# Head scores on half of TensorE's rows, with the two parities of heads side by side

## The chip, the cores and the metric

One Trainium2 chip (trn2), all 8 NeuronCores, one launch. Every core runs the same program on its own data: cores 0 to 3 share the first batch of the input, cores 4 to 7 the second, and each core writes 256 of the 2048 output rows. No core waits for another. The metric is the device time of the slowest core, in microseconds (us), as a median over runs.

## The reference

Two layers follow each other, each of an attention branch and a feed-forward branch. What the change touches is the 16-head attention of the second layer, which exists twice: once with keys and queries after a convolution and a position projection (`_L1_attn_ref`), once plain inside `_L1_ffn_ref`. Cut to what matters:

```python
x  = x + L0_attn(xn) + L0_ffn(xn)          # first layer, 2 x 1024 x 128
xn = layernorm(x)
x  = x + L1_attn(xn) + L1_ffn(xn)          # second layer
# both halves of the second layer hold, with 16 heads of 8 columns:
scores = einsum('bhqd,bhkd->bhqk', q, k) / sqrt(8)
attn   = softmax(scores, axis=-1)
o      = einsum('bhqk,bhkd->bhqd', attn, v)
# L1_ffn then adds o @ Wo + bo, a layernorm, a router over 8 experts (top 2),
# and the sum of the gated experts gelu(h @ We1[e]) @ We2[e], and a last layernorm
```

## The kernel before, in words

**The stages.** The first layer and its feed-forward run from the start to about 160 us, the norm, keys, queries and values of the second layer to about 201 us, the head attention from 201 to 306 us, and the experts to the end. The change touches the head attention and, by one instruction kind, the fill before it.

**Head attention.** It goes over two *sorts* of attention, `a = 0` (the plain one, weights and values in fp32) and `a = 1` (the convolved one, bf16), 4 groups of 4 heads in each (8 groups `g` in all), and 8 tiles `s` of 128 keys in each group: 64 steps, `t = 8 * g + s`. Steps 0 to 31 are of sort 0, steps 32 to 63 of sort 1. A core has 256 query rows of its own.

**Slots.** Keys and queries lie in `kslot[a]` and `qslot[a]`, 128 partitions each. A pair of heads (an even and an odd one) shares one slot of `kslot`: the even head's rows are partitions 0 to 63, the odd head's partitions 64 to 127. A query slot holds one head alone, and its other 64 partitions are zeros (set once by GpSimd), so a matmul over all 128 rows yields the score of that head alone. The parity of a head decides its half.

**Three kinds of work on TensorE in a step** (`ps` is PSUM with 8 banks of 512 fp32 columns):

- *Maxima scores* (`peak_scores`, matmuls on L1029): for one head and one tile of 128 queries, two matmuls of 512 columns into two banks. VectorE reduces the 1024 columns to a negated maximum (`find_peak`, L619). The banks are a ring of two pairs (`ring_bank`): maxima scores number n wait until VectorE has read number n - 2 (`ring_free`). There are 64 of these "peaks", 8 in each group; 11 are made before step 0, the rest follow a table: one in each step, two in steps 0, 1, 3, 7, 12, 17, 22 and 27, the last in step 44.
- *Head scores* (`key_scores`, L1051): keys of the next step against the 256 queries, two matmuls of 256 columns for the even heads into one bank, two for the odd heads into another. ScalarE takes the exponential of each bank (`exps`, L1418). `score_bank` alternates two banks, so scores of one parity wait for the exponential of the step before.
- *Sums* (`sums`, L1065): values against the exponentials of this step, 4 heads in 4 strips of 32 array columns (the trace writes `128*32`), fp32 for sort 0 and bf16 for sort 1. They wait for both exponentials of the step.

The order in a step was written out by hand: head scores of even heads, the step's first peak, head scores of odd heads, a second peak or a turn if there is one, the sums, and then what stands `beside` the step: `position` (L978) in steps 2 and 3, `conv_keys` (L984) in 4 and 5, `conv_values` (L996) in 6 and 7, `conv_queries` (L1006) in 8, `turn_own` (L1113) in 11, `gather` (L1075) in 36, `project` (L1082) in 39, and small work of the router and the first experts (L758, L1092, L1099, L1106, L1135) from step 49 on.

**Maxima come back by a DMA.** When a group's 8 peaks are reduced, GpSimd splits the maxima into three bf16 parts (L1524 to L1528), TensorE turns them (`turn_maxima`, L1036), VectorE copies the result (`keep_turned`, L626) and SyncE's queue writes it into the query slots (L1607). `key_scores` of a group's first tile wait for it (`m_loaded[g]`). The turn of group 3 is in step 18, that of group 4 in step 25, and the first head scores of group 4 are issued in step 31. SyncE's queue works in order: behind the turn of group 3 it issues the DMA of group 3, 16 loads of slots from DRAM for heads 8 to 15 (L1596, L1598), two loads of expert weights of 1 MB each (L1541), and only then waits for the turn of group 4:

```python
            for g in range(ALL_G):
                sp.wait_ge(S["ring_free"], RING_AT["turn", g] + 1)
...
                elif g == 3:
                    load_conv(2)
                    load_conv(3)
                    sp.wait_ge(S["slots_kept"], len(SLOTS))
                    load_first_layers(0)
                    load_second_layers(half)
```

**Before step 0**, the first 11 peaks alternate with `fill_slots` (L948 for keys, L956 for queries), which select the head rows by matmuls on the whole array.

Of the kernel before, what the change touches and what calls it, by code (L numbers as in the profile page):

```python
# [39 lines left out]
GH = 4  # L40
# [149 lines left out]
def build(nc, t, out):  # L190
    ctx = ExitStack()
    with ctx:
# [127 lines left out]
        def blk(s):  # L320
            return slice(s * BLK, (s + 1) * BLK)

        def tile(n):
            return slice(n * P, (n + 1) * P)
# [10 lines left out]
        def own_slot(h):  # L335

            return h % 2 * PAIRS + h // 2
# [7 lines left out]
        def score_bank(n):  # L345

            return 4 + n % 2 if n < THREE_BANKS else (4, 5, 3)[(n - THREE_BANKS + 2) % 3]
# [405 lines left out]
        def _(pe):  # L753
# [259 lines left out]
            def ring_bank():  # L1013
                at = ring.next()
                if at >= 2:
                    pe.wait_ge(S["ring_free"], at - 1)
                return 2 * (at % 2)

            def peak_scores(n):

                g, a, _, h, qt = peak_of(n)
                if n % (2 * GH) == 0:
                    if a:
                        pe.wait_ge(slots_loaded[g % GROUPS], 16 * 2 * GH)
                    else:
                        pe.wait_ge(S["slots_kept"], SLOTS.index(("q", 0, g)) + 1)
                bank = ring_bank()
                for f in range(2):
                    ins = mm(ps[:, bank + f, :], qslot[a][:, own_slot(h), tile(qt)],  # L1029
                             kslot[a][:, h // 2, blk(f)], start=True, stop=True)  # L1030
                ins.then_inc(S["ring_full"], 1)

            def turn_maxima(g):
                pe.wait_ge(S["m_split_ready"], g + 1)
# [2 lines left out]
                                    m_split[:, g % 2].rearrange("p c a k -> p (c a k)"), ident_b[:, :]).then_inc(  # L1037
                    S["ring_full"], 1)

            def key_scores(g, s, par):  # L1040

                a, n = g // GROUPS, 2 * (KT * g + s) + par
                if s == par == 0:
                    pe.wait_ge(m_loaded[g], 32)
                if n >= 2:
                    pe.wait_ge(S["probs_done"], n - 1 if n < THREE_BANKS else n - 2)
                if n == THREE_BANKS:
                    pe.wait_ge(S["ring_free"], ring.n)
                for pair in range(GH // 2):
                    h = GH * (g % GROUPS) + 2 * pair + par  # L1050
                    ins = mm(ps[:, score_bank(n), pair * OWN:(pair + 1) * OWN], kslot[a][:, h // 2, tile(s)],  # L1051
                             qslot[a][:, own_slot(h), :], start=True, stop=True)
                ins.then_inc(S["scores_ready"], 1)

            def sums(g, s):

# [85 lines left out]
            def ring_work(kind, n):  # L1142
                if kind == "peak":
                    peak_scores(n)
                else:
                    turn_maxima(n)
# [10 lines left out]
            for g in range(ALL_G):  # L1157
                for s in range(KT):
                    t = KT * g + s
                    ahead = divmod(t + 1, KT)  # L1160
                    first = 2 if t == 0 else 0
                    for item in RING_STEPS[t][:first]:
                        ring_work(*item)
                    if ahead[0] < ALL_G:
                        key_scores(*ahead, 0)
                    for item in RING_STEPS[t][first:first + 1]:
                        ring_work(*item)
                    if ahead[0] < ALL_G:
                        key_scores(*ahead, 1)
                    for item in RING_STEPS[t][first + 1:]:  # L1170
                        ring_work(*item)
                    sums(g, s)
                    for step in beside.get(t, ()):
                        step()
# [528 lines left out]
```

## Time and profile before

| what | value |
|---|---|
| median of 3 runs | 342.59 us (342.47 to 342.71) |
| profiled execution: span of its slowest core (core 5) | 342.4 us |
| spans of the 8 cores | 336.9 (core 0) to 342.4 us (core 5) |
| busy on core 5: TensorE, VectorE, ScalarE, GpSimd | 301.6, 211.2, 198.8, 47.3 us |
| maxima scores, L1029 | 128 matmuls of 128x512 bf16 |
| head scores, L1051 | 256 matmuls of 128x256 bf16 |
| reductions of maxima, L619 | 64, 1221 ns each |
| exponentials, L1418 | 128, 600 ns each |

The span is the time from the first to the last instruction of a core; the profiled execution's own time is that of its slowest core, 342.4 us, 0.2 us under the median of the runs. Busy time of a TensorE row counts a matmul from its start to its modelled end, and matmuls overlap, so the spacing of starts and the chain of waits are read for what a matmul costs. In a row of the trace `128*128` is the part of the array used (rows * columns), and `128x512` the output.

### The profile page before, as it was taken

The numbers are of one execution on the slowest core, as the hardware profiler recorded it, in microseconds if no ns is written. First come the engines' busy times: TensorE is split into PE (matmuls) and PEld (weight loads), VectorE is DVE, ScalarE is ACT, GpSimd is POOL, SyncE is SP. The second block draws the span as 40 slices with busy tenths as digits, with TensorE's granted clock in tenths as the row PEclk, the third lists the DMA queues.
The fourth block names the chain that finished last, engine by engine and source line by source line (L and its number), as shares of the span: only waits on it lengthen the run. The fifth ranks groups of instructions, "written<-read, shape, count | busy, mean of one in ns | idle before, by whom it ended". The sixth has DMA issues, their size and how long they took to land.

```text
span 342.4 us, 4812 instructions; the slowest of 8 cores (336.9 to 342.4 us)
## 1 busy us (share of the span) xinstructions
PE 301.6 (88%) x1784; PEld 169.7 (50%) x1784; DVE 211.2 (62%) x375; ACT 198.8 (58%) x366; POOL 47.3 (14%) x85
## 2 busy tenths in 40 slices
PE   6889989978899998887966889999998989989992
PEld 2346444535445554863542334554343443457992
DVE  4958796796913431268268679558887997414213
ACT  2167995594436548103543585567676889985440
POOL 3602002210000014141190101011011002000001
PEclk9689998999999999998998999999999999999998
DMA  7967002000001100007000000001027000000000
GB/s 182 337 169 85 19 2 92 0 0 2 0 0 37 57 1 0 2 15 229 3 0 0 0 3 0 33 15 15 7 30 235 3 1 3 0 2 1 2 0 15
DMA packets 10951, 13.67 MB, mean 40 GB/s; under 512 B 5160, under 2 KB 7728, under 8 KB 10544
## 3 DMA queue, kind: packets, MB, share of 16 engines
q1 hardware_dynamic: 10928, 13.37, 14.9%
q8 instruction: 14, 0.23, 0.3%
q14 instruction: 9, 0.07, 0.1%
HBM read 12.86 MB, written 0.46 MB: 39 GB/s over the span
## 4 chain that ended last, share of the span: by engine, by line
PE 52%; DVE 21%; ACT 18%; issue 3%; DMA 2%; POOL 1%; POOLq 0%; SPq 0%; ACTq 0%; DVEq 0%
PE ps L772 9%; PE ps L1029 6%; ACT qk L1418 5%; PE ps L1051 5%; PE ps L1065 5%; PE ps L1186 4%; DVE neg_m L619 4%; PE ps L1135 4%; PE ps L837 3%; PE ps L948 2%; DVE stage L374 2%; DVE big L374 2%; PE ps L779 2%; PE ps L872 2%; DVE st L366 2%
## 5 line engine op out<-in xcount | busy, mean ns | idle before, releaser
L619 DVE TENSOR_REDUCE neg_m<-ps 128x1 f32<-128x1024 f32 x64 | 76.1, 1221 | 18.7 <-PE ps L1029 18.5
L1418 ACT ACTIVATE qk<-ps 128x512 f32<-128x512 f32 (+1 forms) x128 | 73.1, 600 | 20.4 <-PE ps L1051 19.9
L772 PE MATMUL ps<-we,wf 128*128 128x512 f32 x128 | 59.2, 609 | 2.3 <-ACT we L1235 2.3
L772 PEld LDWEIGHTS ps<-we,wf 128*128 128x128 f32 x128 | 23.9, 195 | 28.4 <-issue 27.7
L1051 PE MATMUL ps<-qslot,kslot 128*128 128x256 bf16 x128 | 24.5, 275 | 1.4 <-issue 0.9
L1051 PE MATMUL ps<-qk,kslot 128*128 128x256 bf16 x128 | 23.0, 275 | 1.4 <-DMA qk<-m_t 1.0
L1029 PE MATMUL ps<-kslot,qslot 128*128 128x512 bf16 x64 | 19.6, 398 | 2.9 <-DVE neg_m L619 1.4
L765 PE MATMUL ps<-big,wf 128*128 128x512 f32 x32 | 18.4, 715 | 3.6 <-issue 1.9
L526 DVE TENSOR_REDUCE nm<-ps 128x1 f32<-128x128 f32 (+7 forms) x8 | 6.0, 755 | 24.7 <-PE ps L874 24.7
L1051 PEld LDWEIGHTS ps<-qslot,kslot 128*128 128x128 bf16 x128 | 10.3, 98 | 21.4 <-ACT qk L1418 8.9
L1065 PE MATMUL ps<-qk,wf 128*32 128x256 f32 x256 | 20.5, 391 | 0.0
L1453 ACT ACTIVATE qk<-ps,cols 128x256 f32<-128x256 f32 x32 | 13.0, 477 | 12.3 <-PE ps L1135 12.3
L1029 PE MATMUL ps<-kslot,qk 128*128 128x512 bf16 x64 | 19.1, 380 | 1.2 <-DVE neg_m L619 1.1
L741 DVE SCALAR_TENSOR_TENSOR stage<-ps,gates,stage 128x128 f32<-128x128 f32 x16 | 4.9, 346 | 24.2 <-PE ps L1186 24.2
L1480 POOL TENSOR_SCALAR sd<-mv 128x4 f32<-128x4 f32 (+1 forms) x6 | 2.1, 346 | 127.7 <-DVE mv L369 127.6
L1368 ACT ACTIVATE kslot<-ps,cst 128x512 bf16<-128x512 f32 x16 | 10.8, 687 | 13.5 <-PE ps L948 13.5
L1135 PE MATMUL ps<-stage_t,we 128*128 128x256 f32 x64 | 16.2, 389 | 0.0
L1186 PE MATMUL ps<-we,qk 128*128 128x128 f32 x128 | 15.5, 276 | 0.7 <-ACT qk L1453 0.7
L1186 PEld LDWEIGHTS ps<-we,qk 128*128 128x128 f32 x128 | 15.2, 192 | 1.3 <-ACT qk L1453 1.1
L1051 PEld LDWEIGHTS ps<-qk,kslot 128*128 128x128 bf16 x128 | 9.7, 98 | 11.6 <-ACT qk L1418 5.1
L374 DVE TENSOR_SCALAR stage<-big,mv,rs 128x128 f32<-128x128 f32 x26 | 11.8, 690 | 5.9 <-POOL rs L1481 5.9
L1524 POOL CAST m_split<-neg_m 128x8 bf16<-128x8 f32 x8 | 1.5, 189 | 96.9 <-DVE neg_m L619 96.9
(232 smaller groups left out, 512.8 us busy)
## 6 DMA issues: line engine op xcount, KB each, us to landing
we<-in_L_ffn_We SPq DMA_DIRECT2D x2, 1024.0 KB, 8.5
wf<-in_wf SPq DMA_DIRECT2D x1, 1280.0 KB, 16.8
rot<-in_rot SPq DMA_DIRECT2D x1, 1024.0 KB, 12.2
wf<-in_wf SPq DMA_DIRECT2D x1, 1024.0 KB, 14.8
w<-in_w SPq DMA_DIRECT2D x1, 960.0 KB, 9.8
we<-in_sel_k SPq DMA_DIRECT2D x1, 768.0 KB, 4.5
we<-in_sel_q SPq DMA_DIRECT2D x1, 768.0 KB, 4.7
w<-in_w SPq DMA_DIRECT2D x1, 580.0 KB, 22.5
```

The lines of the kernel that those rows point to most:

```text
L374: ins = v.tensor_scalar(dst(j), src(j), mv[:, s, j, 0:1], rs[:, s, j:j + 1], ALU.subtract, ALU.mult)
L619: v.tensor_reduce(neg_m[:, g % 2, at:at + 1], pair, AX.X, ALU.max, negate=True).then_inc(S["ring_free"], 1)
L765: ins = mm(ps[:, b, :], wf[:, WF[w] + fc * P:WF[w] + (fc + 1) * P], xn_t[:, blk(n)], start=True, stop=True)
L772: ins = mm(ps[:, bank, :], wf[:, at:at + P], src[:, blk(fc)], start=fc == 0, stop=fc == FC - 1)
L1029: ins = mm(ps[:, bank + f, :], qslot[a][:, own_slot(h), tile(qt)], kslot[a][:, h // 2, blk(f)], start=True, stop=True)
L1051: ins = mm(ps[:, score_bank(n), pair * OWN:(pair + 1) * OWN], kslot[a][:, h // 2, tile(s)], qslot[a][:, own_slot(h), :], start=True, stop= ...
L1065: ins = mm(ps[VW * i:VW * (i + 1), 7, 0:OWN], va[a][:, s, GH * (g % GROUPS) + i, :], probs_of(a, step, (i % 2) * 2 * OWN + (i // 2) * OWN, ...
L1135: ins = mm(ps[:, 2 * (e % 2) + half, m * OWN:(m + 1) * OWN], we1[:, at:at + P], o1_t, start=True, stop=True)
L1186: ins = mm(ps[:, 4 + e % 2, tile(j)], qk[:, e % 2, fc * OWN + j * P:fc * OWN + (j + 1) * P], we2[:, at:at + D], start=fc == 0, stop=fc == ...
L1368: ins = fn(kslot[0][:, u, blk(s)], ps[:, slot_bank(i), :], ACT.Identity, bias=cst[:, CST["ones"]:CST["ones"] + 1])
L1418: fn(probs_of(a, step, par * 2 * OWN, 2 * OWN), ps[:, score_bank(n), :], ACT.Exp, scale=HEAD_SCALE[a]).then_inc(S["probs_done"], 1)
L1453: fn(qk[:, e % 2, fc * OWN:(fc + 1) * OWN], ps[:, 2 * (e % 2) + fc // 2, (fc % 2) * OWN:(fc % 2 + 1) * OWN], ACT.Gelu, bias=col("be1", e * ...
```

## The change

`key_scores` and `peak_scores` now take 64 partitions of the slots, those of the head's parity, in place of all 128, so the matmuls use 64 rows of the array (rows 0 to 63 for even heads, 64 to 127 for odd heads) and no longer read the zeros. Number of matmuls, columns, banks and waits stay. In every step of 1 to 44, `scores_beside_peak` issues the head scores of the parity opposite to the step's first peak alternately with that peak: head scores of pair 0, the wait for the ring, first half of the peak, head scores of pair 1, second half of the peak. Where the peak's head is even (`beside_par` is 1), the even head scores go ahead as before; where it is odd, the even head scores are the alternating ones, so their second matmul stands behind the wait for the ring, and the odd ones follow. In step 0 and from step 45 on nothing alternates. `half_rows` gives the slice.

```diff
@@ -1016,7 +1016,10 @@
                     pe.wait_ge(S["ring_free"], at - 1)
                 return 2 * (at % 2)
 
-            def peak_scores(n):
+            def half_rows(h):
+                return slice(64 * (h % 2), 64 * (h % 2) + 64)
+
+            def start_peak(n):
 
                 g, a, _, h, qt = peak_of(n)
                 if n % (2 * GH) == 0:
@@ -1024,11 +1027,17 @@
                         pe.wait_ge(slots_loaded[g % GROUPS], 16 * 2 * GH)
                     else:
                         pe.wait_ge(S["slots_kept"], SLOTS.index(("q", 0, g)) + 1)
-                bank = ring_bank()
-                for f in range(2):
-                    ins = mm(ps[:, bank + f, :], qslot[a][:, own_slot(h), tile(qt)],
-                             kslot[a][:, h // 2, blk(f)], start=True, stop=True)
-                ins.then_inc(S["ring_full"], 1)
+                return ring_bank()
+
+            def peak_half(n, bank, f):
+                g, a, _, h, qt = peak_of(n)
+                return mm(ps[:, bank + f, :], qslot[a][half_rows(h), own_slot(h), tile(qt)],
+                          kslot[a][half_rows(h), h // 2, blk(f)], start=True, stop=True)
+
+            def peak_scores(n):
+                bank = start_peak(n)
+                peak_half(n, bank, 0)
+                peak_half(n, bank, 1).then_inc(S["ring_full"], 1)
 
             def turn_maxima(g):
                 pe.wait_ge(S["m_split_ready"], g + 1)
@@ -1037,20 +1046,35 @@
                                     m_split[:, g % 2].rearrange("p c a k -> p (c a k)"), ident_b[:, :]).then_inc(
                     S["ring_full"], 1)
 
-            def key_scores(g, s, par):
-
-                a, n = g // GROUPS, 2 * (KT * g + s) + par
+            def start_keys(g, s, par):
+
+                n = 2 * (KT * g + s) + par
                 if s == par == 0:
                     pe.wait_ge(m_loaded[g], 32)
                 if n >= 2:
                     pe.wait_ge(S["probs_done"], n - 1 if n < THREE_BANKS else n - 2)
                 if n == THREE_BANKS:
                     pe.wait_ge(S["ring_free"], ring.n)
-                for pair in range(GH // 2):
-                    h = GH * (g % GROUPS) + 2 * pair + par
-                    ins = mm(ps[:, score_bank(n), pair * OWN:(pair + 1) * OWN], kslot[a][:, h // 2, tile(s)],
-                             qslot[a][:, own_slot(h), :], start=True, stop=True)
-                ins.then_inc(S["scores_ready"], 1)
+
+            def key_pair(g, s, par, pair):
+                a, n = g // GROUPS, 2 * (KT * g + s) + par
+                h = GH * (g % GROUPS) + 2 * pair + par
+                return mm(ps[:, score_bank(n), pair * OWN:(pair + 1) * OWN], kslot[a][half_rows(h), h // 2, tile(s)],
+                          qslot[a][half_rows(h), own_slot(h), :], start=True, stop=True)
+
+            def key_scores(g, s, par):
+                start_keys(g, s, par)
+                key_pair(g, s, par, 0)
+                key_pair(g, s, par, 1).then_inc(S["scores_ready"], 1)
+
+            def scores_beside_peak(g, s, par, n):
+
+                start_keys(g, s, par)
+                key_pair(g, s, par, 0)
+                bank = start_peak(n)
+                peak_half(n, bank, 0)
+                key_pair(g, s, par, 1).then_inc(S["scores_ready"], 1)
+                peak_half(n, bank, 1).then_inc(S["ring_full"], 1)
 
             def sums(g, s):
 
@@ -1161,13 +1185,23 @@
                     first = 2 if t == 0 else 0
                     for item in RING_STEPS[t][:first]:
                         ring_work(*item)
-                    if ahead[0] < ALL_G:
-                        key_scores(*ahead, 0)
-                    for item in RING_STEPS[t][first:first + 1]:
-                        ring_work(*item)
-                    if ahead[0] < ALL_G:
-                        key_scores(*ahead, 1)
-                    for item in RING_STEPS[t][first + 1:]:
+                    items = RING_STEPS[t][first:]
+                    if ahead[0] < ALL_G and items and items[0][0] == "peak":
+
+                        beside_par = 1 - peak_of(items[0][1])[3] % 2
+                        if beside_par:
+                            key_scores(*ahead, 0)
+                        scores_beside_peak(*ahead, beside_par, items[0][1])
+                        if not beside_par:
+                            key_scores(*ahead, 1)
+                    else:
+                        if ahead[0] < ALL_G:
+                            key_scores(*ahead, 0)
+                        for item in items[:1]:
+                            ring_work(*item)
+                        if ahead[0] < ALL_G:
+                            key_scores(*ahead, 1)
+                    for item in items[1:]:
                         ring_work(*item)
                     sums(g, s)
                     for step in beside.get(t, ()):
```

## Rows read from the trace of the kernel before

**Rows 1.** Busy by stretch, core 5: length, PE, PEld, DVE, ACT, POOL, clock, DMA, GB/s.
```profile
204.60:229.90 25.30, 25.30 (x233) 12.68 (x232) 16.94 (x17) 14.50 (x28) 1.94 (x10) 1.00 0.05 16
229.90:243.40 13.50, 13.15 (x118) 5.46 (x116) 12.26 (x13) 9.49 (x17) 0.97 (x5) 1.00 0.10 12
```

**Rows 2.** Chain of waits, core 5, sort 0: start us, us, what.
```profile
208.09 1.05 PE ps L978 x2
209.15 0.22 PE ps L1051 x2
...
234.55 0.33 PE ps L1051 x2
234.88 0.43 PE ps L1029 x2
235.31 0.22 PE ps L1051 x2
235.53 0.57 PE ps L1065 x8
```

**Rows 3.** Timeline of VectorE, core 5: start us, us, what, idle before.
```profile
231.83 4.74 DVE L619 TENSOR_REDUCE neg_m<-ps 128x1 f32<-128x1024 f32 x4 [0.25 <-PE ps L1029]
...
239.98 3.49 DVE L619 TENSOR_REDUCE neg_m<-ps 128x1 f32<-128x1024 f32 x3 [0.25 <-PE ps L1029]
243.38 0.20 DVE L626 COPY m_t<-ps 24x128 bf16<-24x128 bf16 x1
```

**Rows 4.** Timeline of SyncE's queue, core 5.
```profile
243.61 1.47 SPq L1607 DMA_DIRECT2D qslot<-m_t  x2
...
253.02 1.42 SPq L1541 DMA_DIRECT2D we<-in_L_ffn_We  x2
255.23 12.64 SPq L1607 DMA_DIRECT2D qk<-m_t  x4
```

**Rows 5.** Chain of waits, core 5, where sort 1 begins.
```profile
260.28 3.84 DMA qk<-m_t
264.12 0.05 issue
264.17 0.39 PE ps L1051 x2
264.56 0.45 PE ps L1029 x2
265.01 0.02 issue
265.03 1.24 DVE neg_m L619
...
267.14 0.22 PE ps L1065 x4
```

**Rows 6.** Core 1: its span, the turn's copy, its first head scores of sort 1.
```profile
core 1: 341.1 us, clock 0.973
...
243.16 0.20 DVE L626 COPY m_t<-ps 24x128 bf16<-24x128 bf16 x1
...
L1051 PE MATMUL ps<-qk,kslot x128: 269/273/283, 262.9 to 303.8; 128*128 128x256 bf16 x128
```

**Rows 7.** Busy time by stretch, core 1, then core 5 (columns as in rows 1).
```profile
260.00:264.00 4.00, 4.00 (x39) 1.79 (x40) 3.33 (x4) 3.03 (x6) 0.97 (x5) 1.00 0.22 60
...
260.00:264.00 4.00, 3.13 (x32) 1.30 (x28) 3.26 (x3) 2.49 (x5) 0.97 (x5) 1.00 0.71 205
```

**Rows 8.** Timeline of ScalarE, core 5, sort 1.
```profile
267.18 5.38 ACT L1418 ACTIVATE qk<-ps 128x512 bf16<-128x512 f32 x9 [0.36 <-PE ps L1051]
...
279.00 9.46 ACT L1418 ACTIVATE qk<-ps 128x512 bf16<-128x512 f32 x16 [0.51 <-PE ps L1051]
```

**Rows 9.** Chain of waits, core 5: the fill before step 0, and step 52.
```profile
197.65 0.43 PE ps L1029 x2
198.08 0.77 PE ps L948 x3
198.84 0.43 PE ps L1029 x2
...
293.39 0.63 PE ps L1135 x2
294.01 0.23 PE ps L1051 x2
294.33 1.09 ACT qk L1418 x2
```

## The prediction

> **What bounds the kernel now.** I read the busy time by stretch first, then the chain of waits, then the timelines of VectorE, SyncE's queue and ScalarE. From 204.6 to 229.9 us (steps 1 to 11) TensorE is busy all the time [rows 1]: it is the bound, and what shortens it there shortens the kernel. The chain of an ordinary step of sort 0 is TensorE alone: head scores 0.33, a peak 0.43, head scores 0.22, sums 0.57, together 1.55 us [rows 2]. From 229.9 to 243.4 (steps 12 to 18) TensorE is still nearly full, but VectorE has only 13.50 - 12.26 = 1.24 us idle [rows 1]: it reduces four peaks in 4.74 us without a gap, 1.19 each [rows 3], so it is the bound as soon as TensorE gains a little.
>
> Then a third bound decides. Group 4's first head scores need a DMA, and the chain on core 5 waits for it till 264.12 [rows 5]. SyncE's queue is tied to the copy of turn 3, at 243.38 [rows 3]: it issues group 3's DMA at 243.61, 16 slot loads, two weight loads of 1 MB each from 253.02, and then group 4's DMA at 255.23 [rows 4], behind 2 MB. The data of core 5 still flow at 205 GB/s in the mean from 260 to 264 us, on core 1 at 60 [rows 7]. So core 5 reaches sort 1 at 264.17 - 243.38 = 20.8 us after that copy whatever TensorE does. Core 1 needs 262.9 - 243.16 = 19.7 [rows 6] and shows no wait for this DMA: it has room. In sort 1 ScalarE is the bound, 9 exponentials in 5.38 us and 16 in 9.46 [rows 8], 1.2 us for the two of a step.
>
> **The change part by part.** *Overlap.* No row shows two row halves at work together; between no overlap and a full one I take the full one, since strips of columns do overlap: 4 sums of 256 columns in bf16 take 0.22 us [rows 5] where two head scores of 256 columns in turn take 0.22 as well [rows 2]: one after another they would take 0.44. In a paired step, one parity's head scores (0.22) then lie beside the peak (0.43) on the other half, and the step loses 0.22. The Trainium skill (TensorE: Matmul & The Clock Gate, Measured speedup vs the span model) has 3.07 times for four strips of 32 rows; by that three quarters of a full overlap, the saving would be some 0.16 a step.
>
> Steps 1 to 11 hold 11 such savings, 2.4 us. In steps 1 and 7 the second peak is of the other parity too and can start beside the first one's second half: 0.2 each, 2.8 in all. Step 2 gives 0.35 back, since its peak must wait for the reduction of peak 13. This leaves 2.4 before switches.
>
> *Switches of the array's shape.* Head scores after sums (128*32) take 0.33, after whole-array work 0.22 [rows 2]: a change of shape costs 0.11. Before, head scores and peaks had the shape of the whole-array work; now they don't. Every change between them is new, and its price is not in the trace: at least 0 (as the same half kept), at most about the 0.11 of strips. I take 0.11, as the sums' change is the nearest row. The Trainium skill (TensorEngine Tiling (Array Packing), Key Properties) states that a change of tiling mode drains the engine, while a change of tile within a mode doesn't; this speaks against the change in exactly these places, and by a free switch the sum would be the rival's below. Ordinary steps have two switches as before, at no new cost.
> - Fill before step 0: peaks alternate with fills on the chain [rows 9], 7 changes from 191 us on: +0.77.
> - Steps 2, 3, 4, 5, 8 and 11, where whole-array work precedes head scores: 6 x 0.11 = +0.66. Strip work in 6 and 7 had its switch already.
> - From step 49 on, head scores behind router and expert work, as 0.63 then 0.23 then ScalarE [rows 9], some 5 times on the chain, which is otherwise ScalarE's: +0.55; the odd scores run beside the even ones once there, -0.1. Net +0.45.
>
> *Up to the copy of turn 3.* Steps 1 to 11 give 2.4 - 0.66 = 1.75 less. Steps 12 to 18 would save 7 x 0.22 = 1.5 on TensorE, but VectorE's idle time allows 1.24 at most; part of it lies behind the first peak of step 12, so I take 0.7, a total of 2.4. With the fill the copy comes 1.65 us earlier, at 241.7. Group 2's DMA could then be late by some 0.4 in step 15; VectorE's backlog (four reductions in a row [rows 3]) covers that.
>
> *From the copy to sort 1.* 12 more paired steps (19 to 30) would save 2.6 us; on core 5 all of it turns into a longer wait for group 4's DMA, from 20.8 - 19.7 = 1.1 us to about 3.7, since the 20.8 us run from the copy. The cost of the faster steps is nothing here, and so is their gain. Core 1 and the even cores, which issue the slot loads faster, may gain more; they are not the slowest.
>
> *Sort 1.* Peak 50 no longer waits behind the two head scores it used to follow (264.17, then 264.56 [rows 5]): -0.2 for VectorE, which carries the chain to 279 us. Steps 32 to 44 save 0.22 on TensorE beside a ScalarE that needs 1.2 us per step anyway [rows 8]: nothing. In half of the paired steps the even head scores now stand behind the wait for the ring, so ScalarE gets them later. In step 39, behind the division of `heads_out`, this is 0.7 us, but the chain there runs over VectorE and the turn: nothing. If that cover fails, 0.6 (one exponential).
>
> *Sum.* +0.77 - 2.4 - 0.2 + 0.45 = -1.4 us. The profiled execution has a span of 342.4 and the median is 342.59, 0.2 above: 342.4 - 1.4 = 341.0 for the execution, 341.2 for the median.
>
> **The rivals.**
> - *Free switches.* The shape 64*128 costs nothing against 128*128. For it: same columns. Against it: 0.11 at every change the trace shows. Then 0.77 and 0.55 stay out, and the copy comes 2.8 us earlier instead of 2.4: -2.8 - 0.2 - 0.1 = -3.1, 339.5 us.
> - *The DMA doesn't hold the slowest core.* If the weight loads of the slowest core land as on core 1 (60 GB/s over 4 us is 0.24 MB, so the data end by about 261.2, 18.0 us after its copy [rows 6, 7]), 19.7 - 18.0 = 1.7 more comes through: 339.5 us; with free switches too, 337.8. Against it: the wait of 3.84 us on the chain [rows 5].
> - *No overlap: slower.* The two halves work one after another, as when one half's weights or results go through a path that both use. The point that decides it is the spacing in steps 1 to 11. No step shortens; 0.77 + 0.66 + 0.55 remain: +1.9, 344.5 us. Slower by over 0.2% from an overlap of under about a third of the 0.22. For it: no row shows halves together. Against it: strips do overlap. Were a change of half also 0.11, some four a step, steps 1 to 44 would be 0.4 longer and the time beyond 355 us.
> - *The change doesn't reach the end:* partial overlap (0.1 a step) is eaten by the switches: 342.4 us.
> - *A lower clock.* The granted clock is 1.00 in these stretches [rows 1]; with both halves at work it might fall. At 0.9 TensorE's 40 us to turn 3 grow by a tenth, 4: slower, 345 us.
>
> **How the numbers follow.** About 0.2% (0.7 us) is what a measurement of this kernel can tell from no change. Chances: forecast 0.42 (own range 340.2 to 342.2, a fifth of it within 0.2%), free switches 0.15, the DMA not holding 0.14, no overlap 0.16 with the dearer halves 0.02 of that, partial overlap 0.08, lower clock 0.05. Faster: 0.34 + 0.15 + 0.14 = 0.63. Same: 0.08 + 0.08 = 0.16. Slower: 0.16 + 0.05 = 0.21. The range goes down to 338.6, which leaves out the case of both gains together, and up to 344.2, which leaves out about half of the no-overlap case and the tails above.
>
> **What the profile after would show.** Right: in steps of sort 0, starts of sums 1.33 apart where they were 1.55; head scores behind L978, L984, L1135 taking 0.33, not 0.22; VectorE with hardly a gap from 229 us to the copy of turn 3, which stands 1 to 2.5 us earlier against its core; a wait of core 5 or another odd core for `qk<-m_t` of over 2.5 us; ScalarE's cadence in sort 1 unchanged. Wrong: steps still 1.55 apart (no overlap), head scores behind whole-array work at 0.22 (free switch), the first head scores of sort 1 less than 20 us after the copy of turn 3 on the slowest core, or a granted clock under 1.00 between 201 and 285 us.

## The result, and the profile after

The kernel after takes 358.48 us (median of 4 runs, 357.13 to 360.07), the kernel before 342.53 us on the same chip (342.37 to 342.71): a ratio of 1.046 [1.043, 1.050]. Forecast were 341.2 us and at most 344.2. On some chips some of the cores, in pairs, ran at a lower clock in many executions, whatever the kernel (in e6 below cores 2 to 5 show 0.90 and 353 to 355 us, the other four 0.98 and 336 to 339); times, ratios and comparisons below leave these out, so some experiments rest on one execution or on single cores.

All eight cores are longer, and all have a lower mean clock:

```profile
core 0: 348.9 us, clock 0.902
core 1: 358.3 us, clock 0.877
...
core 4: 346.6 us, clock 0.905
core 5: 349.1 us, clock 0.929
```

The slowest is now core 1. Its stages, against core 5 of before:

| stage | before, core 5 | after, core 1 | difference |
|---|---|---|---|
| first head scores of sort 0 | 201.3 | 200.4 | -0.9 |
| sort 0, first to last head scores | 61.0 | 57.1 | -3.9 |
| last head scores of sort 0 to the first of sort 1 | 1.9 | 5.7 | +3.8 |
| sort 1, first to last head scores | 40.9 | 56.0 | +15.1 |
| from there to the end | 37.3 | 39.1 | +1.8 |

The sum is 15.9 us, the difference of the spans (358.3 - 342.4). Nearly all of it lies in sort 1, whose length the forecast left unchanged. The starts come from the form rows of the head scores (the durations in ns are least, median and greatest, then come the first and last start); first core 5 of before, then core 1 of after:

```profile
L1051 PE MATMUL ps<-qslot,kslot x128: 269/273/283, 201.3 to 262.3; 128*128 128x256 bf16 x128
L1051 PE MATMUL ps<-qk,kslot x128: 269/273/283, 264.2 to 305.1; 128*128 128x256 bf16 x128
```

```profile
L1062 PE MATMUL ps<-qslot,kslot x128: 266/269/417, 200.4 to 257.5; 64*128 64x256 bf16 x128
L1062 PE MATMUL ps<-qk,kslot x128: 368/416/418, 263.2 to 319.2; 64*128 64x256 bf16 x128
```

In sort 1 one head score takes 416 ns where it took 273, with the same number of columns. The slices of the span say why (the page's row of the granted clock, core 1, 40 slices of 9 us):

```profile
PEclk9689999999999999999979899999955555557999
```

Seven slices stand at 5. Busy time by stretch, core 1 (columns as in [rows 1]):

```profile
228.00:264.20 36.20, 30.81 (x295) 10.35 (x294) 29.06 (x29) 22.48 (x43) 2.91 (x15) 0.96 0.28 69
264.20:285.00 20.80, 20.80 (x128) 6.98 (x127) 14.47 (x14) 11.94 (x22) 0.97 (x5) 0.50 0.01 1
285.00:306.40 21.40, 21.30 (x128) 7.29 (x125) 9.16 (x22) 15.52 (x30) 1.93 (x7) 0.50 0.00 1
306.40:342.40 36.00, 35.31 (x217) 23.96 (x216) 9.56 (x32) 20.16 (x45) 0.00 (x0) 0.72 0.00 1
```

The last numbers of a line are the granted clock, the share of the DMA engines and GB/s. The granted clock is 0.50 (1.2 of 2.4 GHz) for all of sort 1, while TensorE is busy 20.80 of 20.80 us; it comes back during the experts' work. It isn't the wait for the DMA alone that takes it. Core 0 has no such wait, and falls ten microseconds later:

```profile
266.00:270.00 4.00, 3.81 (x44) 1.40 (x43) 3.96 (x5) 3.15 (x6) 0.97 (x5) 1.00 0.01 4
270.00:274.00 4.00, 2.65 (x18) 1.50 (x18) 3.33 (x4) 1.57 (x4) 0.00 (x0) 0.74 0.00 0
274.00:278.00 4.00, 4.00 (x25) 1.27 (x22) 2.21 (x2) 2.33 (x5) 0.00 (x0) 0.50 0.01 2
```

There TensorE is busy 2.65 of 4 us, around the division of `heads_out`; then it is full again, and the clock stays at 0.50. All eight cores came down to 0.50 in sort 1; only cores 5 and 7 had some of it back, from 272 to 286 us and again for some 4 us near the end of sort 1. At 272 us half rows with their peaks were still the steady work there, right behind the 16 fp32 matmuls of `gather` over all rows; core 1 had the same `gather` at 274 us and stayed at 0.50.

The chain of waits of core 1 shows the forecast's own steps beside this (start us, us, what; L1062 are head scores, L1034 maxima scores, L1089 sums):

```profile
208.10 1.06 PE ps L978 x2
209.16 0.33 PE ps L1062 x4
...
259.32 3.88 DMA qk<-m_t
263.20 0.05 issue
...
268.24 0.65 PE ps L1034 x2
268.89 0.34 PE ps L1089 x3
```

and, behind step 8:

```profile
224.81 0.33 PE ps L1062 x4
225.14 0.43 PE ps L1034 x2
225.57 0.57 PE ps L1089 x8
```

These rows show three things. A step of sort 0 is now 0.33 + 0.43 + 0.57 = 1.33 us, against 1.55 [rows 2]: the second parity's head scores have vanished beside the peak. Head scores behind `position` take 0.33, not 0.22 [rows 2]: the switch of shape is real. And in sort 1 a peak takes 0.65 where it took 0.43 in sort 0. Turn 3's copy stands at 239.4 us on core 5 and at 240.9 on core 1, counted from the first head scores of sort 0 2.5 and 1.7 us earlier than before; 2.4 were forecast. On core 1 these scores began in a stretch with a clock of 0.64 (204 to 208 us), which costs 0.9 of its 57.1 us. ScalarE, the bound of sort 1 before [rows 8], has become a waiter (page, the row of the exponentials; the last number is the idle time that head scores ended; before it was 19.9):

```profile
L1452 ACT ACTIVATE qk<-ps 128x512 f32<-128x512 f32 (+1 forms) x128 | 70.2, 598 | 39.0 <-PE ps L1062 38.8
```

### The profile page after: what moved, and what is told of

It reads as the page before. It is cut to its first block, busy times and chain, and to the rows that moved or that the text cites. A ratio compares the mean times of both kernels' runs of the same rounds, so it can differ in the third digit from the quotient of the medians.

```text
span 358.3 us, 4812 instructions; the slowest of 8 cores (346.6 to 358.3 us)
## 1 busy us (share of the span) xinstructions
PE 317.4 (89%) x1784; PEld 163.8 (46%) x1784; DVE 210.8 (59%) x375; ACT 196.2 (55%) x366; POOL 47.4 (13%) x85
## 4 chain that ended last, share of the span: by engine, by line
PE 59%; DVE 24%; ACT 10%; issue 3%; DMA 2%; POOL 1%; POOLq 0%; SPq 0%; DVEq 0%; ACTq 0%
PE ps L1062 9%; PE ps L1034 7%; PE ps L772 7%; PE ps L1089 7%; PE ps L1159 5%; PE ps L1220 4%; DVE neg_m L619 4%; PE ps L948 2%; DVE stage L374 2%; PE ps L779 2%; PE ps L837 2%; DVE big L374 2%; PE ps L872 2%; DVE big L482 2%; DVE big L494 2%
## 5 line engine op out<-in xcount | busy, mean ns | idle before, releaser
L1452 ACT ACTIVATE qk<-ps 128x512 f32<-128x512 f32 (+1 forms) x128 | 70.2, 598 | 39.0 <-PE ps L1062 38.8
L772 PE MATMUL ps<-we,wf 128*128 128x512 f32 x128 | 58.0, 599 | 1.5 <-ACT we L1269 1.5
L1062 PE MATMUL ps<-qk,kslot 64*128 64x256 bf16 x128 | 30.0, 406 | 4.6 <-DMA qk<-m_t 4.6
L1034 PE MATMUL ps<-kslot,qk 64*128 64x512 bf16 x64 | 25.3, 485 | 0.2
L1062 PE MATMUL ps<-qslot,kslot 64*128 64x256 bf16 x128 | 21.2, 279 | 1.6 <-issue 0.8
L1089 PE MATMUL ps<-qk,wf 128*32 128x256 f32 x256 | 21.6, 408 | 0.0
L1034 PE MATMUL ps<-kslot,qslot 64*128 64x512 bf16 x64 | 18.4, 430 | 2.1 <-ACT qslot L1408 1.4
L1159 PE MATMUL ps<-stage_t,we 128*128 128x256 f32 x64 | 20.1, 457 | 0.0
L1062 PEld LDWEIGHTS ps<-qk,kslot 64*128 64x128 bf16 x128 | 8.4, 111 | 22.9 <-issue 10.2
L1062 PEld LDWEIGHTS ps<-qslot,kslot 64*128 64x128 bf16 x128 | 8.1, 94 | 20.4 <-ACT qk L1452 14.5
L1220 PEld LDWEIGHTS ps<-we,qk 128*128 128x128 f32 x128 | 16.4, 203 | 0.4
```

Source lines behind the costliest of these rows:

```text
L772: ins = mm(ps[:, bank, :], wf[:, at:at + P], src[:, blk(fc)], start=fc == 0, stop=fc == FC - 1)
L1034: return mm(ps[:, bank + f, :], qslot[a][half_rows(h), own_slot(h), tile(qt)], kslot[a][half_rows(h), h // 2, blk(f)], start=True, stop=True)
L1062: return mm(ps[:, score_bank(n), pair * OWN:(pair + 1) * OWN], kslot[a][half_rows(h), h // 2, tile(s)], qslot[a][half_rows(h), own_slot(h) ...
L1089: ins = mm(ps[VW * i:VW * (i + 1), 7, 0:OWN], va[a][:, s, GH * (g % GROUPS) + i, :], probs_of(a, step, (i % 2) * 2 * OWN + (i // 2) * OWN, ...
L1159: ins = mm(ps[:, 2 * (e % 2) + half, m * OWN:(m + 1) * OWN], we1[:, at:at + P], o1_t, start=True, stop=True)
L1220: ins = mm(ps[:, 4 + e % 2, tile(j)], qk[:, e % 2, fc * OWN + j * P:fc * OWN + (j + 1) * P], we2[:, at:at + D], start=fc == 0, stop=fc == ...
```

## The experiments

**The theories.** *Rows*: matmuls on 64 of the 128 rows, in a stretch with little whole-array work, lose the clock at the first wait and don't bring it back; the order doesn't matter. *Order*: the alternation of the two halves does it. *Wait*: the wait for group 4's DMA does it, and without that nothing would fall. The experiments e1 to e4 take one part of the change at a time, the later ones narrow down where the rows matter.

**e1: half rows, the order of before.**

```diff
-                    if ahead[0] < ALL_G and items and items[0][0] == "peak":
+                    if False:
```

> Half rows as in the changed kernel, with the order of before in every step. Theory 'rows' (matmuls on half of the rows keep TensorE's granted clock from staying up in sort 1, where TensorE has less than full work): the clock is 0.50 over most of sort 1 here too, and the time is 352 to 362 us. Theory 'order' (the alternation, with its wait for the ring ahead of the first scores, is what starves the engines): clock 1.00 throughout and 340 to 344 us. Theory 'wait' (a wait of some 4 us for group 4's DMA lets the clock fall): as the changed kernel on the cores that wait, 1.00 on the others.

It took 357.71 us, ratio 1.043 [1.039, 1.047]. Sort 0 is 55.9 us long (core 0, 199.2 to 255.1), no longer than with the alternation, so the overlap of peak and head scores of the other half comes in plain order too. The clock is at 0.50 from 268 us on core 0. On cores 3 and 5, which wait for group 4's DMA, sort 1 is 55.4 and 55.9 us long, in plain order, as on core 1 of the change. The order is not the cause.

**e2: all rows, the new order.**

```diff
             def half_rows(h):
-                return slice(64 * (h % 2), 64 * (h % 2) + 64)
+                return slice(0, P)
```

> The new order with all 128 rows, so nothing can overlap. Theory 'rows': clock 1.00 in sort 1 as before, time within 1 us of before (341.5 to 343.5 us), as the order alone costs nothing. Theory 'order': the clock falls in sort 1 or ScalarE idles more, 346 us or more. Theory 'wait': as before, since the wait for the DMA stays at about 1 us.

345.31 us, ratio 1.007 [1.004, 1.010]. The clock is 1.00 throughout sort 1. It differs from the change by rows alone, so that is for *rows*; but at most 343.5 us were expected, and the kernel isn't at the time of before. Sort 1 is 42.7 us long against 40.9 (core 4: 262.3 to 305.0), sort 0 61.6 against 61.1. The timeline of ScalarE shows the place, core 4 of e2 and then of the kernel before (start us, us, count at x, idle before and what ended it):

```profile
269.20 1.08 ACT L1452 ACTIVATE qk<-ps 128x512 bf16<-128x512 f32 x2 [0.43 <-PE ps L1062]
270.55 1.08 ACT L1452 ACTIVATE qk<-ps 128x512 bf16<-128x512 f32 x2 [0.27 <-PE ps L1062]
272.40 2.38 ACT L1452 ACTIVATE qk<-ps 128x512 bf16<-128x512 f32 x4 [0.76 <-PE ps L1062]
276.05 1.09 ACT L1452 ACTIVATE qk<-ps 128x512 bf16<-128x512 f32 x2 [1.27 <-PE ps L1062]
```

```profile
264.66 5.38 ACT L1418 ACTIVATE qk<-ps 128x512 bf16<-128x512 f32 x9 [0.36 <-PE ps L1051]
270.92 3.01 ACT L1418 ACTIVATE qk<-ps 128x512 bf16<-128x512 f32 x5 [0.87 <-PE ps L1051]
```

Nine exponentials without a gap became twos and fours with gaps of 0.27 to 1.27 us: head scores that stand behind the wait for the ring reach ScalarE late. With all rows used there is no overlap to pay for it, so the new order costs 1.8 us in sort 1 and 0.5 in sort 0 by itself.

**e3: half rows in sort 0 alone (peaks below 50, keys of `a == 0`), the new order.**

```diff
-            def half_rows(h):
-                return slice(64 * (h % 2), 64 * (h % 2) + 64)
+            def half_rows(h, half=True):
+                return slice(64 * (h % 2), 64 * (h % 2) + 64) if half else slice(0, P)
...
-                return mm(ps[:, bank + f, :], qslot[a][half_rows(h), own_slot(h), tile(qt)],
+                return mm(ps[:, bank + f, :], qslot[a][half_rows(h, n < 50), own_slot(h), tile(qt)],
...
-                return mm(ps[:, score_bank(n), pair * OWN:(pair + 1) * OWN], kslot[a][half_rows(h), h // 2, tile(s)],
+                return mm(ps[:, score_bank(n), pair * OWN:(pair + 1) * OWN], kslot[a][half_rows(h, a == 0), h // 2, tile(s)],
```

> Half rows only in steps whose head scores are of sort 0 (up to step 30 and peaks up to number 49), all rows in sort 1; new order everywhere. Theory 'rows': the overlap's gain before sort 1 stays (copy of turn 3 some 2.4 us earlier against the first exponential), the clock stays 1.00 in sort 1, and the time is 339.5 to 342 us, the longer wait for group 4's DMA included. Theory 'wait': the wait of 3 to 4.6 us is still there on the odd cores, so their clock falls in sort 1 and the slowest core takes 350 us or more. Theory 'order': 350 us or more.

345.25 us, ratio 1.007 [1.004, 1.010], where at most 342 were expected: missed. On the slowest core (5) the terms can be read: sort 1 begins 61.5 us after sort 0 (200.8 to 262.3), where before took 62.9 (201.3 to 264.2): 1.4 less, though the head scores of sort 0 ended 4.3 us sooner (258.0 against 262.3). The rest went into the wait:

```profile
258.16 4.05 DMA qk<-m_t
262.22 0.05 issue
262.26 0.39 PE ps L1062
```

Sort 1 is then 43.6 us long (40.9 before) and the tail the same 37.3. With the start 0.5 earlier: -0.5 - 1.4 + 2.7 = +0.8, which is 343.2 - 342.4. Of the 2.7, 1.8 is the order, as on cores 0 and 1 of the same execution (42.7), and 0.9 is the clock: it fell at the wait here too, and came back within a few microseconds:

```profile
263.00:284.00 21.00, 19.45 (x156) 8.40 (x155) 17.02 (x17) 14.85 (x28) 0.97 (x5) 0.94 0.01 1
284.00:305.00 21.00, 19.40 (x163) 9.68 (x163) 10.32 (x40) 18.72 (x39) 1.93 (x7) 1.00 0.01 2
```

This kernel differs from the change by the rows of sort 1 alone. Behind a wait of 4.05 us its core 5 has 0.94 in the mean over the next 21 us and then 1.00; behind one of 3.88 us core 1 of the change has 0.50 to the end of sort 1. So the wait lets the clock fall with either; with half rows it stayed down.

**e4: the change, with group 4's DMA ahead of the two weight loads of 1 MB.**

```diff
                     load_conv(3)
+                elif g == GROUPS:
                     sp.wait_ge(S["slots_kept"], len(SLOTS))
                     load_first_layers(0)
                     load_second_layers(half)
```

> The changed kernel with the two 1 MB loads of expert weights issued behind group 4's DMA instead of ahead of it, so that no core waits for that DMA. Theory 'wait': the clock stays 1.00 in sort 1 and the time is 335 to 339 us. Theory 'rows': sort 1 begins up to 4 us earlier on the odd cores, the clock still falls to 0.50 in sort 1 on every core, and the time is 350 to 358 us.

350.61 us (three executions, 349.83 to 351.84), no interval. No core waits for `m_t` any more, and all eight still fall to 0.50; core 0 has sort 1 at 50.2 us (256.2 to 306.4). *Wait* as the sole cause is out: taking the wait away gives some 8 of the 16 us, and the clock is low without it. On core 1, the slowest before this edit, it is 11.0 (358.3 to 347.3): the way from the first head scores of sort 0 to those of sort 1 is 5.5 us shorter (57.3 against 62.8), and sort 1 itself 5.8 (50.2 against 56.0), since the clock falls later. Other cores gain less and are then the slowest.

**e5: half rows in sort 0 alone, the order of before, group 4's DMA ahead of the weights.** The edits of e1, e3 and e4 together:

```diff
-                    if ahead[0] < ALL_G and items and items[0][0] == "peak":
+                    if False:
...
+                elif g == GROUPS:
                     sp.wait_ge(S["slots_kept"], len(SLOTS))
```

and `half_rows(h, n < 50)`, `half_rows(h, a == 0)` as in e3.

> Half rows only up to step 30 (head scores of sort 0, peaks up to number 49), the order of before everywhere, and group 4's DMA ahead of the two 1 MB loads. If the halves overlap in the plain order too, as the run with half rows in the old order suggests (first to last head scores of sort 0 in 56.0 us, before 61.1), if all rows keep the clock at 1.00 in sort 1, and if the old order gives back 1.8 us there (40.9 us from first to last head scores of sort 1, 42.7 in the new order), then the time is 337.5 to 339.5 us, faster than before. If the alternation was needed for the overlap: 341 us or more.

339.7 us (four executions, 339.1 to 340.0), ratio 0.992 [0.990, 0.994]: faster than before by less than 1%, and just above the 337.5 to 339.5 expected. Sort 0 is 56.0 us on core 3 (203.1 to 259.1), sort 1 begins 0.9 later and is 40.9 us long, at clock 1.00. Core 3 is the slowest since its sort 0 begins late, 5.9 us behind that of core 0 (197.2), and its span is 5.9 us longer: its clock stood at 0.50 from 184 to 196 us, in the fill, where that of core 0 was at 1.00.

**e6: the kernel before, with the edit of e4.**

```diff
                     load_conv(3)
+                elif g == GROUPS:
                     sp.wait_ge(S["slots_kept"], len(SLOTS))
```

> The kernel before, with group 4's DMA ahead of the two 1 MB loads: the control for the run above. My account has a wait of 1 us on three odd cores and room on the others, so at most 1 us comes off the slowest core: 341.5 to 342.8 us. If the time falls by 3 us or more, the gain of the run above would be that of the DMA and not of the halves.

342.6 us (eight executions), ratio 1.001 [0.999, 1.003]. The move of the DMA is worth nothing while sort 0 is long, so the gain of e5 needs the overlap.

**e7: the change, with one matmul of 256 columns over all rows ahead of each pair of head scores in sort 1.** It writes columns that the head scores then overwrite, so it adds work and no result.

```diff
+                if g >= GROUPS:
+                    mm(ps[:, score_bank(n), 0:OWN], ident_b[:, :], kslot[1][:, 0, 0:OWN], start=True, stop=True)
```

> The changed kernel with more work: ahead of each head scores of sort 1 one matmul of 256 columns over all 128 rows into the same bank, which the head scores then overwrite (64 in all, 6.8 us at 2.4 GHz, and their switches of shape). Theory 'rows': work over all rows keeps the granted clock up, so sort 1 runs at 1.00 or nearly, the time falls below the changed kernel's 358.5 to 343 to 350 us in spite of the added work. If the clock falls because the halves overlap or because TensorE has waits, and not because half of the rows stand still, it falls here too, and the time is 360 us or more.

383.16 us against 343 to 350 expected, no interval: a miss as a number, and mixed as evidence. Cores 2 and 6 kept the clock at 1.00 through the whole of sort 1, which no core of the kernel after does; core 6, then core 3 of the same execution:

```profile
264.00:284.00 20.00, 19.89 (x168) 7.27 (x167) 17.16 (x18) 13.88 (x26) 1.37 (x7) 1.00 0.01 2
```

```profile
264.00:284.00 20.00, 20.00 (x107) 5.00 (x108) 10.86 (x10) 8.88 (x16) 0.97 (x5) 0.50 0.01 1
```

Cores 1, 5 and 7 fell at the DMA wait and came back after some 15 us. Core 3 fell there and stayed at 0.50, with the added work at that clock, which makes 383.5 us. Cores 0 and 4 fell late, at about 293 and 298 us, and stayed down. Whole-array work seems to help to hold the clock; so much of it was not enough on every core, and why one core fell and another didn't wasn't settled.

**e8: e5 without its edit of the DMA** (half rows in sort 0, the order of before).

> Half rows only up to step 30, the order of before, the DMAs as before. Against the same with the new order (345.4 us) this takes out the cost of the order in sort 1, 1.8 us: 343 to 344 us. Against the first kernel of this call it leaves the wait for group 4's DMA in place: odd cores wait 3 to 4 us there, in which the clock can fall for a short while, and come back since sort 1 uses all rows. If the order costs nothing: 345 us or more.

One execution counts, with 343.79 us and spans of 334.1 to 342.0. That is the time expected, and one execution: inconclusive, in favour of the DMA edit being needed for e5's gain. In it cores 3, 5 and 7 wait some 4 us for the DMA, fall to 0.50 and come back, and their sort 1 is 43.1, 42.1 and 42.0 us long where it is 40.9 on the others.

**e9 and e12: where the rows matter.** All four kernels e9 to e12 have the order of before and the DMA edit, so they differ from e5 and e6 by rows alone. In e12 all of the change's half rows are there; in e9 only the head scores of steps 46 on, where no peak is left to overlap with.

```diff
-                return mm(ps[:, score_bank(n), pair * OWN:(pair + 1) * OWN], kslot[a][half_rows(h), h // 2, tile(s)],
+                return mm(ps[:, score_bank(n), pair * OWN:(pair + 1) * OWN], kslot[a][half_rows(h, KT * g + s >= 46), h // 2, tile(s)],
```

> Half rows everywhere, the order of before, group 4's DMA first: it differs from the faster kernel (half rows up to step 30 only, 340.0 us) by the rows of sort 1 alone. Theory 'rows': the clock falls to 0.50 in sort 1 on every core though none waits for the DMA, and the time is 348 to 355 us. If the rows of sort 1 don't matter: clock 1.00 and 339 to 341 us.

> All rows everywhere but in the head scores of steps 46 to 63, which stand without peaks and where nearly nothing lies beside anything; order of before, group 4's DMA first. Before, TensorE's clock was 1.00 there with head scores and sums as its only steady work. Theory 'rows': all cores go to 0.50 some microseconds after the first such scores (about 280 us) and stay there until the experts; the time is 347 to 354 us. Theory 'overlap' (it is the pairing of two halves, which leaves the array less busy): nothing overlaps here, the clock stays 1.00, 342 to 344 us.

e12 has no whole execution that counts; 348 to 355 us were expected. Its cores 2 to 5 take 342.7 to 348.3 us, and each falls to 0.50 in the early part of sort 1 without a wait for `m_t`. Core 3 of e12, then core 3 of e5, at the same point:

```profile
264.00:268.00 4.00, 3.78 (x46) 1.57 (x44) 3.96 (x5) 3.09 (x7) 0.97 (x5) 1.00 0.02 4
268.00:272.00 4.00, 3.19 (x15) 1.52 (x15) 3.56 (x4) 1.79 (x4) 0.00 (x0) 0.65 0.00 0
272.00:290.00 18.00, 17.90 (x110) 5.38 (x109) 9.19 (x16) 13.02 (x24) 1.93 (x7) 0.50 0.01 2
```

```profile
268.00:272.00 4.00, 3.55 (x38) 1.57 (x30) 3.84 (x4) 3.09 (x6) 0.97 (x5) 1.00 0.00 0
272.00:290.00 18.00, 16.49 (x140) 8.28 (x140) 12.31 (x23) 15.82 (x30) 1.93 (x7) 1.00 0.01 2
```

Sort 1 is 49.9 us long on that core of e12 (257.4 to 307.3) and 40.9 on that of e5.

e9 took 348.2 us in the one execution that counts; in the profiled one cores 0, 1, 4 and 5 take 342.1 to 346.5. It is the cleanest pair of the study: up to step 45 it is e6. Core 0 of e9, then core 0 of e6:

```profile
280.00:284.00 4.00, 3.75 (x34) 1.54 (x32) 3.83 (x8) 3.93 (x8) 0.81 (x5) 1.00 0.00 0
284.00:288.00 4.00, 3.50 (x31) 1.42 (x27) 1.67 (x5) 3.76 (x9) 1.13 (x3) 0.73 0.02 6
288.00:292.00 4.00, 4.00 (x29) 1.79 (x28) 0.94 (x4) 2.32 (x6) 0.00 (x0) 0.50 0.00 0
300.00:304.00 4.00, 4.00 (x26) 1.22 (x22) 1.29 (x7) 2.59 (x6) 0.00 (x0) 0.50 0.00 0
```

```profile
284.00:288.00 4.00, 3.55 (x38) 1.65 (x34) 1.88 (x5) 3.95 (x10) 0.05 (x1) 1.00 0.03 6
288.00:292.00 4.00, 3.91 (x35) 2.27 (x36) 0.83 (x5) 3.56 (x9) 0.00 (x0) 1.00 0.00 0
300.00:304.00 4.00, 3.22 (x27) 1.88 (x26) 0.00 (x0) 3.54 (x6) 0.00 (x0) 1.00 0.00 0
```

Same matmuls, same order, about the same busy time where it begins (3.50 and 3.55 of 4 us). Two halves are hardly at work together: on core 0 four head scores span 0.92 and 0.88 us in e9 and 0.93 and 0.88 in e6, and only the last four before the fall 0.51 against 0.61. Only the rows differ, and the clock goes from 1.00 to 0.50. Here a half-row matmul gains next to nothing and costs the clock. Whether it is the count of rows or the shape `64*128` as such isn't told apart by any run.

**e10: half rows only in steps 32 to 45 and peaks from 50.**

```diff
-                return mm(ps[:, bank + f, :], qslot[a][half_rows(h, False), own_slot(h), tile(qt)],
+                return mm(ps[:, bank + f, :], qslot[a][half_rows(h, n >= 50), own_slot(h), tile(qt)],
...
-                return mm(ps[:, score_bank(n), pair * OWN:(pair + 1) * OWN], kslot[a][half_rows(h, KT * g + s >= 46), h // 2, tile(s)],
+                return mm(ps[:, score_bank(n), pair * OWN:(pair + 1) * OWN], kslot[a][half_rows(h, 32 <= KT * g + s < 46), h // 2, tile(s)],
```

This is against e9.

> Half rows only in the head scores of steps 32 to 45 and the peaks beside them (50 to 63); all rows before and after; order of before, group 4's DMA first. In the changed kernel two cores came back to 1.00 in this stretch and lost it where the peaks end, six lost it at the wait around the division in step 36 to 39. Theory 'rows' with the peaks' work as a help: some or all cores fall near step 38 for some 10 us and come back once all rows work again from step 46; 343 to 349 us. If half rows with peaks hold the clock: 341.5 to 343.5 us.

No whole execution counts, against 343 to 349 us expected; in the profiled one cores 2 to 7 do. Core 2 held 1.00 and took 339.2 us, with half rows in those steps. Cores 3 to 7 (342.5 to 344.6) fell at 272 to 276 us and came back at 288 to 293, some 5 us after steps from 46 on worked on all rows. Core 4:

```profile
272.00:276.00 4.00, 3.06 (x20) 1.28 (x18) 3.96 (x6) 2.26 (x5) 0.00 (x0) 0.69 0.00 0
276.00:280.00 4.00, 4.00 (x24) 1.49 (x22) 1.44 (x3) 1.92 (x5) 0.00 (x0) 0.50 0.01 2
292.00:296.00 4.00, 3.91 (x36) 2.31 (x34) 0.95 (x4) 3.63 (x7) 0.00 (x0) 1.00 0.00 0
```

Here a full TensorE on all rows brought the clock back; on half of them it stayed at 0.50 to the end of sort 1 on core 1 of the change. Half rows don't always lose it, as core 2 shows.

**e11, e13, e14: does the fill want all rows?** e11 is e5 with peaks 0 to 10, those among the fills, on all rows (`11 <= n < 50`), which takes away 7 switches; e13 is e11 again on another chip, beside e5 once more as e14.

> The faster kernel (half rows up to step 30, old order, group 4's DMA first) with all rows also in the 11 peaks ahead of step 0, which alternate with whole-array fills. If a change between the half shape and the whole array costs 0.11 us, 7 changes on the chain come off, 0.8 us, and a clock that stood at 0.50 for 4 to 12 us on seven cores between 184 and 200 us may come back sooner: 338 to 339.5 us, 0.5 to 2 us under that kernel. If the changes of shape cost nothing: 340 us.

> The kernel with half rows from peak 11 to step 30, all rows ahead and after, old order, group 4's DMA first, once more beside the next one on one chip. If the changes of shape in the fill cost 0.11 us each, and half rows there cost clock too, it is 0.5 to 2 us faster than the next one and at 338 to 339.5 us where before is at 342.5 to 343.5.

> The kernel with half rows also in the 11 peaks ahead of step 0: 339.5 to 340.5 us. Level with the one above if neither the changes of shape nor the rows of the fill cost anything.

e11 has no execution that counts. e13 took 338.9 us, ratio 0.988 [0.980, 0.995], e14 339.6, ratio 0.989 [0.982, 0.996], both as expected; the core spans that count average 334.55 us in e13 (50 spans) and 335.31 in e14 (54), 0.76 less, where 7 switches of 0.11 make 0.77. The intervals overlap. The clock in the fill is part of it: between 184 and 192 us it falls on two cores in the profile of e13 and on six in that of e14. So this last step leans towards e13 and isn't shown.

## Why the prediction was wrong

**The step that failed is the clock.** The prediction read a granted clock of 1.00 in these stretches [rows 1] and took it as given for sort 1, where it counted the steps as unchanged. Its rival of a lower clock was a different thing: both halves at work together, 0.9, up to turn 3, 4 us. It got 0.05. What happened is half the clock, in sort 1, and with half of the rows at work, not from too much work: +15.1 us. Shown by pairs that differ in rows alone: e1 and the kernel before, the change and e2, the change and e3 (rows of sort 1), e5 and e12 (40.9 and 49.9 us of sort 1 on core 3), e6 and e9. The matmuls of the kernel before, half of whose rows meet zeros, kept TensorE at 2.4 GHz in sort 1. In sort 0 the half rows kept or regained the clock: between 204.6 and 229.9 us its mean is 0.95 and 0.96 on cores 0 and 1, which came from 0.50 back to 1.00, and 1.00 on the others; there each step has 8 fp32 sums over 128 rows of keys (0.57 of 1.33 us), in sort 1 there are 4 bf16 sums in 0.22 us [rows 5]. That this is the difference between the sorts is argued, not shown; e7, which adds whole-array work to sort 1, points to it on two cores.

The Trainium skill (TensorE: Matmul & The Clock Gate, What's actually happening) says that the gate follows how busy TensorE has been, and that its ratio takes one of two values. The two levels, 0.50 and 1.00, are what the rows of the compared cores show, and the falls on cores 1 and 0 stand behind idle time, as the page has it; that of core 0 in e9 doesn't stand out so, with 3.50 of 4 us busy, where e6 kept 1.00 with 3.55. And by busyness alone core 1, busy 20.80 of 20.80 us, would have had its clock back in sort 1. The measurement decides: rows in use count too.

**The order of sort 1 was priced at nothing, and costs 1.8 us at full clock.** The prediction saw that even head scores would stand behind the wait for the ring and found a cover for it (VectorE and the turn), with 0.6 if that failed. e2 shows the cover isn't there: ScalarE, the bound, waits at several steps, not at one. With 0.5 in sort 0, the new order costs 2.3 us. In the change itself, at half the clock, little of that is left: e1 without the new order is only 0.8 us under it. And the order buys nothing: e1 has sort 0 at 55.9 us in plain order, the change at 56.2 (core 3). The alternation was meant to put one parity's head scores beside the peak; in e1 they overlap in plain order too.

**The wait for group 4's DMA** was foreseen as the place where the gain of steps 19 to 30 goes: 3.7 us were forecast for core 5, and 3.82 stand on its chain, with sort 1 beginning 21.1 us after the copy of turn 3 (20.8 forecast). But core 1, which was said to have room, waits as long (3.88) and begins 22.3 us after its copy; it is the slowest now. What was missed is the second price of the wait: it is the idle time at which cores 1, 5 and 7 lose the clock. e4 gives 8 us for its removal (358.48 - 350.61 = 7.9), 11.0 on core 1.

**What held.** The saving of a paired step is 0.22 us, and the starts of sums are 1.33 apart. So two halves overlap in full; by the ratio that the Trainium skill (TensorE: Matmul & The Clock Gate, Measured speedup vs the span model) states for four strips of 32 rows the estimate was 0.16, and the measurement decides. The switch costs 0.11 (L978 to L1062, 0.33). Whether the seven new switches in the fill cost their 0.77 isn't shown; the clock there moves the start of sort 0 by more (e5, core 3). VectorE's backlog before turn 3 is there: five reductions in 5.75 us, then four in 4.74 with 0.42 between. Without the failed steps, and with the DMA moved, the forecast's overlap gives a faster kernel, as e5 shows at 0.992.

## What to carry to other kernels

Before rows of the array are given up, read the granted clock of the stretch and ask what holds it: a matmul over zeros can be free and still be what keeps TensorE at 2.4 GHz. Here half rows paid in sort 0, where two halves run side by side and whole-array work is dense among them, and not in sort 1; try them stretch by stretch, leave the rest on all rows, and look at the clock of each stretch, not at TensorE's busy share, which reads 100% at half speed. A change that speeds one stage should come with a look at the transfer that the next one waits for, and an order that delays the input of the bounding engine by a tenth of a step has a price even where another engine seems to carry the chain.

## What the runs showed of the hardware

- Matmuls on 64 of 128 rows with TensorE full (20.80 of 20.80 us, core 1) stayed at a granted clock of 0.50; on all rows it came back (e10, 292 to 296 us; e3, core 5). With fp32 sums over all rows among them it came back on half rows too (sort 0, core 1). A fall was seen behind a wait (the DMA at 259 to 263 us on core 1), in a stretch with 2.65 of 4 us busy (core 0), and on half rows alone with 3.50 of 4 us busy (e9, core 0).
- Two head scores of 256 columns on one half of the rows and a peak of two times 512 on the other overlap in full (0.22 us of 0.22), in plain program order too (e1).
- A change between `128*128` and `64*128` costs 0.11 us, as one between `128*128` and strips of 32 columns does [rows 2].
